# A graph stage's last part moved into its second walk, and a sort beside the walks spread to three stages a body from the end of the first walk on

## The chip, the core and the metric

The kernel runs as one program on one core of a Trainium2 chip. The metric is the device time of one execution in microseconds (us). The median of three executions of the kernel before is 5021.78 us (5019.63 to 5026.38).

## The reference, cut to what matters

```python
def gat_layer(h, W, al, ar, b, src, dst, residual):      # 6250 nodes, 106250 edges, 4 heads of 64
    feat = (h @ W).reshape(n_nodes, 4, 64)
    el, er = (feat * al).sum(-1), (feat * ar).sum(-1)
    e = leaky_relu(el[src] + er[dst], 0.2)
    ex = exp(e - segment_max(e, dst)[dst])
    rst = segment_sum(ex[:, :, None] * feat[src], dst) / segment_sum(ex, dst)
    if residual:
        rst = rst + h.reshape(n_nodes, 4, 64)
    return elu(rst + b).reshape(n_nodes, 256)

h = gat_layer(layernorm(x), W1, al1, ar1, b1, src, dst, residual=False)
h = gat_layer(h, W2, al2, ar2, b2, src, dst, residual=True)
x = x + h                                   # 6250 x 256
x = x + expert_ffn(layernorm(x))            # routed by a third attention layer
```

The third attention layer has a list of its own: 131072 edges drawn over 8192 nodes, and 4 heads of 4 numbers. Its scores pick two of four experts for each node. Both edge lists are inputs, so the kernel has to sort them by target on the chip.

## The kernel before, in words

**Layout.** Nodes are ranked by their number of edges and stand in 50 tiles of 128, one node on each partition. Edges are grouped by target into units of 32 slots, and a unit is used four slots at a time. One such use is a *step*: four gathers on POOL (`gather`, line 558), each bringing one row of 264 numbers per partition from a table in HBM into ring buffer s, then scoring, weighing and summing. Four steps are a *body*, and a *walk* over all steps of a layer has 58 bodies here in each of the two graph layers.

**Stages.** Up to about 568 us: load x, normalise it and project it, and sort the first list (`ordering`, `sort`, `steps`, `slots`). From 568 to 1943 us the first walk (`walk("gnn1")`), from 1943 to 3147 the second (`walk("gnn2")`). From 3147 to 3377 a loop over the 25 pairs of tiles, called `fin2`. After that the steps and slots of the expert list, a projection loop (`projf`), the third walk beside the experts' products (3697 to 4775), and the mixing of the experts' outputs.

**What DVE does in a body** (`walk`, line 1402). For each step: score the gathered rows (lines 1463 to 1479; the first of these, line 1463, waits for the gathers), weigh them (line 1486, one operation of 1040 numbers a partition; it frees the ring buffer), let TensorE sum the four products (line 908), rescale the running sum of the tile (line 1495) and add TensorE's sum to it (line 1502). The score of the next step is interleaved with this. What comes between add and next score is the side work of the body: `beside(t)` and, in the first walk, `slot`.

**The slot of the first walk** (lines 1416 to 1438). A tile whose edges are done is finished in the next body: each body carries one such finish, for the tile that the step list names (`finished`), spread over its four steps. Step 0: divide, add the bias, take the minimum with 0. Step 1: after ScalarE's exponential, the elu (line 1428). Step 2: wait for the scatter of the slot before (`hold` on `slot_out`), copy the tile's node indices (line 1431), clear the sum, and copy the finished features into `big2` (line 1434), where the second layer's residual finds them. TensorE projects them with W2. Step 3: copy the target scores and give the slot to POOL. POOL's `slot_write` (line 602) scatters the row into the second layer's table. It is issued one body later, behind the four gathers of that body's step 0:

```python
for s in range(STEPS):
    if s == 1 and written is not None:
        slot_write(written + 1)
    ...
    for r in range(ROUNDS):
        gather(c["ring"][s][:, r, :], table[L], ...)
```

Engines and queues work in the order in which the program was written; an operation starts when its own semaphores allow it and the one ahead of it on the engine has been issued. Gathers into ring buffer s wait until DVE has weighed that buffer's last rows. SP loads, a body ahead, the index lists (`idx`), places and tile numbers (`tid`) of the steps. DVE reads the tile numbers into registers with `value_load`, since they choose the column of the running sum: four a body, and a fifth for `finished` in the first walk.

**Beside the walks.** The first walk begins with 40 bodies in 8 turns of 5 that carry a histogram of the expert list; then come the ranks and places of that list (1450 to 1532 us), and the remaining 18 bodies as a loop with nothing beside them but the slot. The second walk begins with 39 bodies, written out one by one, each with four stages of a bitonic sort of the expert list's keys on DVE (`sort`, line 1201, 154 stages, most of them two comparisons of 128x512 or the like), one stage per step; the other 19 bodies are a loop.

**`fin2`** (`aggregate`, line 1658, and `tiles_loop`, line 619). For each tile of the second layer's sums: divide, add the residual from `big2`, add the bias, elu (exponential on ScalarE), add x, which POOL gathered by the tile's node numbers, and scatter the result to `x2` in HBM in the nodes' own order.

## Time and profile before

| | before |
|---|---|
| median of the runs | 5021.78 us |
| the profiled execution's own time | 5015.53 us |
| its span | 5013.7 us |
| POOL busy, of the span | 3125.6 us, 62% |
| DVE busy | 3117.7 us, 62% |
| PE busy (matmuls) | 2613.9 us, 52% |
| ACT busy | 800.1 us, 16% |
| granted TensorE clock, mean | 0.74 of full speed |

The profile comes from one execution, and the span is the time from its first to its last instruction. Busy is the time in which an engine executes something; register loads, branches and the issuing of DMAs are not counted. POOL's time is nearly all the issuing of row gathers: 2736 of them in the walks, 0.965 us each on average. No engine is busy for two thirds of the time, so the shares alone tell little; the stages have different limits. Rows of groups give the busy time, the mean of one instruction in ns, and the idle time ahead of them with what ended it: "<-issue" means that the engine waited for nothing but its own instruction stream (register loads and branches among it), "<-DMA ring<-table,idx" that it waited for gathered rows.

### The profile page before, as it was taken

Reading aid. Unit: us, or ns where it says so; the run is one execution under the profiler, and the core shown is the slowest. Engines: PE = TensorE matmul, PEld = TensorE weight load, DVE = VectorE, ACT = ScalarE, POOL = GpSimd, SP = SyncE. Lnnn points to the kernel's source line nnn. Section 1 sums busy time; section 2 is a strip of 40 time slices with the busy share of each in tenths; the row PEclk is TensorE's granted clock in tenths of the full one; section 3 lists DMA queues with packets and bytes.
Section 4 is the critical chain, followed back from the end, with each engine's and each line's share of the span. In section 5 each row is a group of like instructions: output and inputs, shape, how many; then the busy total and the mean of one; then the engine's idle time right before and its main releaser. Section 6 shows DMA issues by size and latency. Waiting matters only on the chain. (4 is left out here: it accounts for less than half of the span.)

```text
span 5013.7 us, 71099 instructions
## 1 busy us (share of the span) xinstructions
PE 2613.9 (52%) x11994; PEld 1967.2 (39%) x11996; DVE 3117.7 (62%) x11046; ACT 800.1 (16%) x2548; POOL 3125.6 (62%) x3214
## 2 busy tenths in 40 slices
PE   5500265666655554555555555001379999999300
PEld 4300144444434343333333333001257777777200
DVE  8899477777776666888888555653533333333354
ACT  2100011111111110000000000000234444444100
POOL 1131677777765776777777777445467777777722
PEclk9755578777777777777877777555579999999655
DMA  3000344344433444444443444212112222222134
GB/s 99 27 3 6 69 103 105 104 104 105 102 84 80 107 106 85 106 106 103 105 101 99 109 109 105 58 56 60 34 31 38 35 37 36 37 35 37 23 113 150
DMA packets 302918, 377.84 MB, mean 75 GB/s; under 512 B 181383, under 2 KB 214024, under 8 KB 302788
## 3 DMA queue, kind: packets, MB, share of 16 engines
q0 software_dynamic: 136432, 298.94, 26.1%
q1 hardware_dynamic: 144752, 44.72, 3.9%
q10 hardware_dynamic: 21604, 32.98, 1.8%
q14 instruction: 114, 0.93, 0.1%
q8 instruction: 16, 0.26, 0.0%
HBM read 318.88 MB, written 57.65 MB: 75 GB/s over the span
## 5 line engine op out<-in xcount | busy, mean ns | idle before, releaser
L558 POOL DMA_INDIRECT ring<-table,idx x2736 | 2639.9, 965 | 943.3 <-issue 813.7
L908 PE MATMUL bank<-prod,ident 128*128 128x260 f32 x3712 | 1320.0, 517 | 1136.7 <-DVE prod L1486 1133.7
L908 PEld LDWEIGHTS bank<-prod,ident 128*128 128x128 f32 x3712 | 906.3, 256 | 1489.0 <-issue 1317.0
L1463 DVE TENSOR_TENSOR zbuf<-ring,er 128x16 f32<-128x16 f32 x684 | 121.2, 177 | 1143.1 <-DMA ring<-table,idx 759.4
L1486 DVE TENSOR_TENSOR prod<-ring,bank 128x1040 f32<-128x1040 f32 x464 | 571.3, 1231 | 2.5 <-issue 0.4
L1037 PE MATMUL bank<-region 128*128 128x256 f32 x1600 | 436.7, 420 | 73.8 <-ACT region L784 73.8
L670 ACT ACTIVATE bank<-escore 128x20 f32<-128x20 f32 x464 | 88.5, 191 | 2020.0 <-DVE escore L1476 2011.8
L1037 PEld LDWEIGHTS bank<-region 128*128 128x128 f32 x1600 | 313.3, 206 | 169.7 <-ACT region L784 91.1
L1028 PE MATMUL bank<-big,region 128*128 (+1 forms) x3200 | 376.5, 279 | 5.0 <-DVE row_f L1629 5.0
L1028 PEld LDWEIGHTS bank<-big,region 128*128 128x128 f32 x3200 | 367.0, 194 | 22.9 <-issue 22.9
L886 PE MATMUL bank<-ident,region 128*50 128x128 f32 x2 | 0.8, 410 | 488.2 <-DVEq L1278 488.2
L1502 DVE TENSOR_TENSOR big<-big,bank 128x260 f32 x464 | 194.2, 419 | 95.2 <-PE bank L908 94.1
L1099 DVE TENSOR_TENSOR region<-iota_b,region 128x1024 bf16<-128x1024 bf16 x464 | 220.4, 526 | 36.2 <-PE bank L845 27.8
L1495 DVE TENSOR_TENSOR big<-big,bank 128x260 f32 x464 | 197.1, 425 | 30.4 <-issue 2.6
L784 ACT ACTIVATE region<-bank,b1cols 128x128 f32<-128x128 f32 x800 | 212.7, 411 | 7.0 <-PE bank L1028 4.0
L562 POOL DMA_INDIRECT gnn_order<-region x50 | 57.6, 1152 | 217.3 <-DVEq L1174 202.4
L886 PEld LDWEIGHTS bank<-ident,region 128*50 128x50 f32 x2 | 0.2, 118 | 488.8 <-DVEq L1278 488.8
L670 ACT ACT_TABLE_LOAD x108 | 138.6, 1283 | 300.8 <-issue 298.9
L558 POOL DMA_INDIRECT region<-gnn_sorted,gnn_nodes x50 | 48.1, 961 | 198.1 <-issue 198.1
L562 POOL DMA_INDIRECT result<-prod,gi x50 | 51.2, 1024 | 170.0 <-DVE prod L1872 162.4
L670 ACT ACTIVATE eprob<-escore 128x20 f32<-128x20 f32 x220 | 48.1, 219 | 638.6 <-DVE escore L1476 635.8
L1038 PE MATMUL bank<-b2rows,ones_row 1*128 1x256 f32 x400 | 149.0, 454 | 0.0
(338 smaller groups left out, 3708.6 us busy)
## 6 DMA issues: line engine op xcount, KB each, us to landing
ring<-table,idx POOLq DMA_INDIRECT x2736
expert_outputs<-region ACTq DMA_DIRECT2D x100, 256.0 KB
region<-expert_outputs SPq DMA_DIRECT2D x50, 512.0 KB, 4.2
idx<-gnn_slots SPq DMA_DIRECT2D x472, 2.0 KB
table<-row ACTq DMA_DIRECT2D x50, 132.0 KB
big<-in_x SPq DMA_DIRECT2D x5, 1280.0 KB, 11.4
region<-in_L_ffn_W SPq DMA_DIRECT2D x2, 2048.0 KB, 12.3
place<-gnn_steps SPq DMA_DIRECT2D x240, 0.0 KB
```

Source lines behind the costliest of these rows:

```text
L558: pool.indirect_dma_start(tile, None, tab, bass.IndirectOffsetOnAxis(ap=index.bitcast(U32), axis=0)).then_inc(sem, 16)
L670: act.activation(to[s][:, :, :], escore[s][:, :, :], ACT.Exp).then_inc(S(f"walk_probs{s}"), 1)
L784: a = act.activation(hT[e][:, f, :], bank[e][:, f * P:(f + 1) * P], ACT.Gelu, bias=b1cols[:, e * FCH + f:e * FCH + f + 1])
L908: m = pe.matmul(bank[s % 2][:, 0:w], ident[:, :], prod[s % 2][:, r, :], start=(r == 0), stop=(r == ROUNDS - 1))
L1028: m = pe.matmul(bank[e][:, f * P:(f + 1) * P], w1_sb[:, e, h, f * P:(f + 1) * P], big2[:, bass.ds(k * DIM + h * P, P)], start=(h == 0), st ...
L1037: pe.matmul(y, hT[e][:, f, :], w2_sb[:, e, f, :], start=(f == 0), stop=False)
L1038: pe.matmul(y, ones_row[:, :], b2rows[:, e, :], start=False, stop=True).then_inc(S("expert_out"), 1)
L1099: V.tensor_tensor(to, iota_b[:, 0:n, :].unsqueeze(1).to_broadcast(shape), value[:, c].rearrange("p (j u) -> p j u", u=NEAR).unsqueeze(2).t ...
L1463: m = mine.put(V.tensor_tensor(zbuf[:, :, :], rg[s][:, :, w:w + 4], er[:, hc].unsqueeze(1).to_broadcast([P, ROUNDS, HEADS]), ALU.add))
L1486: V.tensor_tensor(pr, rg[s][:, :, 0:w].rearrange("p r (h d) -> p r h d", h=HEADS), probs[s][:, 0:ROUNDS, :].unsqueeze(3).to_broadcast([P, ...
L1495: return mine.put(V.tensor_tensor(tot, tot, probs[t % STEPS][:, ROUNDS, :].unsqueeze(2).to_broadcast([P, HEADS, d + 1]), ALU.mult))
L1502: V.tensor_tensor(total(t), total(t), part, ALU.add).then_inc(S("walk_added"), 1)
```

## The change

- The loop `fin2` goes, with `aggregate`. The second walk gets a slot of its own, `last_slot`: each body finishes one tile. Step 0: divide, add from `big2`, minimum with 0. Step 1: elu after ScalarE's exponential, then wait for the scatter of the slot before, wait for x, and add x into the row buffer. Step 2: copy the node indices and give the slot to POOL. POOL scatters the row to `x2` in the next body, behind its first four gathers, as in the first walk; three scatters are left after the walk.
- x must therefore lie by rank: `ranked_x` gathers its 50 tiles on POOL right after the first list's ordering, and ScalarE stores them by chunks of five tiles to `x_ranked` in HBM. In the second walk SP loads one tile of it (128 KB) per body, after DVE has used the last one.
- The first walk's copy into `big2` becomes an add of the second layer's bias.
- The expert list's sort gives three stages a body, at steps 1 to 3, in place of four. It begins in 12 bodies of the first walk, taken out of that walk's last loop and written out, and goes on in the first 40 bodies of the second walk (39 before).
- The projection loop's first gather is asked for ahead of the expert list's steps and slots. Two pairs of semaphores of the gates become one pair.

```diff
+            def ranked_x():
+
+                for n in range(TILES):
+                    h, j = (n // RANKED_TILES) % 2, n % RANKED_TILES
...
+                    if j == 0 and n >= 2 * RANKED_TILES:
+                        pool.wait_ge(S(f"ranked_x_out{h}"), 16 * (n // (2 * RANKED_TILES)))
+                    gather(x_got[h][:, j * DIM:(j + 1) * DIM], t["x"], nodes["gnn"][:, n, 0:1], S(f"ranked_x_in{h}"))
...
-        SORT_BODIES = -(-(17 * 18 // 2 + 1) // STEPS)
+        SORT_EARLY = 12
+        SORT_BODIES = -(-(17 * 18 // 2 + 1) // (STEPS - 1)) - SORT_EARLY
...
+                def load_x(k):
+                    hold(sp, S("walk_tid_in0"), (done + k) * 16 + 32)
+                    q = sp.value_load(tid[0][0:1, 2:3], min_val=0, max_val=TILES)
+                    if not isinstance(k, int):
+                        hold(sp, S("slot_x_used"), k)
+                    sp.dma_start(slot_x_got, x_ranked.rearrange("(n p) w -> n p w", p=P)[bass.ds(q, 1), :, :].rearrange("n p w -> (n p) w")).then_inc(S("slot_x_in"), 16)
...
                 with sp.Fori(0, n) as k:
...
+                    if L == "gnn2":
+                        load_x(k + 1)
...
                         if s == 1 and written is not None:
-                            slot_write(written + 1)
+                            slot_write(written + 1 if L == "gnn1" else done + written + 2)
...
-            tiles_loop("fin2", t["x"], x2_dram, tmp, ahead=1)
             sources("ffn")
...
+                def last_slot(k, s, q, mine):
...
+                    if s == 1:
+                        dve.wait_ge(S("slot_exp"), done + k + 2)
+                        mine(V.scalar_tensor_tensor(slot_x, slot_neg, -1.0, slot_x, ALU.add, ALU.max))
+                        hold(dve, S("slot_out"), (done + k) * 16 + 32)
+                        dve.wait_ge(S("slot_x_in"), k * 16 + 16)
+                        V.tensor_tensor(row[0][:, 0:DIM], slot_x, slot_x_got, ALU.add).then_inc(S("slot_x_used"), 1)
+                    if s == 2:
+                        dve.wait_ge(S("slot_x_used"), k + 1)
+                        mine(V.tensor_copy(gi[0][:, :], home[:, at(1)]))
+                        dve.sem_inc(S("slot_index"), 1)
...
-                        mine(V.tensor_copy(big2[:, at(DIM)], slot_x))
+                        mine(V.tensor_tensor(big2[:, at(DIM)], slot_x, vecs[:, 5, :], ALU.add))
...
-                            if s == 0 and L == "gnn1":
+                            if s == 0 and on_pe:
                                 finished[t // STEPS] = dve.value_load(tid[0][0:1, 2:3], min_val=0, max_val=TILES)
...
+                    ffn_sort.append(sort("ffn"))
+                    for k in range(SORT_EARLY):
+                        body([HIST_BODIES + k], lambda t: next(ffn_sort[0], None) if t % STEPS else None)
+                    at = HIST_BODIES + SORT_EARLY
                 if L == "gnn2":
 
-                    stages = sort("ffn")
                     for k in range(SORT_BODIES):
-                        body([k], lambda t: next(stages, None))
+                        body([k], lambda t: next(ffn_sort[0], None) if t % STEPS else None)
                     at = SORT_BODIES
...
-            first_gather("fin2", "gnn")
-            with dve.Fori(0, PAIRS) as k:
-                line.enter(k, 2 * 8)
-                by_turns([aggregate("fin2", k, i, vecs[:, 5, :], True) for i in range(2)])
...
+            first_gather("projf", "ffn")
             steps("ffn")
             slots("ffn")
-            first_gather("projf", "ffn")
```

How instructions now stand on DVE, in a body of the second walk between the score of step 2 (its last operation, `top`) and the weighing of that step (`prod`); `region` holds the sort's keys, `vecs` the slot's features, `row` the row to be scattered. Before:

```order
L1476 TENSOR_TENSOR escore<-top,tmax 128x4
L1479 TENSOR_TENSOR top<-tmax 128x4
L1224 TENSOR_TENSOR region<-region 128x512
L1225 TENSOR_TENSOR region<-region 128x512
L1463 ISA
L1463 TENSOR_TENSOR zbuf<-ring,er 128x16
L1486 TENSOR_TENSOR prod<-ring,bank 128x1040
```

And now (another stage of the sort, so its comparisons have another shape):

```order
L1534 TENSOR_TENSOR escore<-top,tmax 128x4
L1537 TENSOR_TENSOR top<-tmax 128x4
L1257 TENSOR_TENSOR region<-region 128x256x2
L1258 TENSOR_TENSOR region<-region 128x256x2
L1462 REGISTER_ALU
L1463 SCALAR_TENSOR_TENSOR vecs<-vecs 128x256
L1466 TENSOR_TENSOR row<-vecs 128x256
L1521 ISA
L1521 TENSOR_TENSOR zbuf<-ring,er 128x16
L1544 TENSOR_TENSOR prod<-ring,bank 128x1040
```

Between the stage of the sort and the next step's score now stand the elu and the add into the row buffer, with their three waits.

The same on POOL, the second walk and what follows it; a loop's body stands between its UNCONDITIONAL_BRANCH and COMPARE_AND_BRANCH. Before, the walk is a loop of 16 gathers, and `fin2` follows, the gathers and scatters of x among it:

```order
L616 UNCONDITIONAL_BRANCH
L616 ISA
L181 REGISTER_ALU
L558 DMA ring<-table,idx 128x264 x16
L616 REGISTER_ALU
L616 COMPARE_AND_BRANCH
L558 DMA ring<-in_x,gi_in 128x256 x2
...
L562 DMA x<-ring,gi 6400x256 x2
...
L558 DMA region<-ffn_sorted,ffn_nodes 128x32 x50
```

And now, from the third body of the walk on:

```order
L633 UNCONDITIONAL_BRANCH
L633 ISA
L181 REGISTER_ALU
L572 DMA ring<-table,idx 128x264 x4
L181 ISA
L576 DMA x<-row,gi 6529x256
L572 DMA ring<-table,idx 128x264 x12
L633 ISA
L633 COMPARE_AND_BRANCH
...
L572 DMA region<-ffn_sorted,ffn_nodes 128x32 x50
```

One scatter stands behind the first four gathers of each body, and what is left out behind the loop is three more scatters; then come the expert list's gathers.

## Rows read from the trace of the kernel before

**Rows 1.** Stretches: start:end, length, busy us (x instructions) by engine, clock.

```profile
1532.00:1899.00 367.00, 207.58 (x646) 150.31 (x646) 242.65 (x848) 56.94 (x169) 274.96 (x288) 0.75 0.44 105
1943.00:2766.00 823.00, 444.26 (x1248) 304.10 (x1248) 676.64 (x1996) 29.75 (x156) 623.91 (x627) 0.77 0.43 104
2766.00:3126.00 360.00, 203.06 (x576) 141.09 (x576) 206.85 (x721) 13.73 (x72) 272.24 (x288) 0.76 0.44 108
```

**Rows 2.** Groups of DVE instructions, 1532 to 1899 us: first walk's loop.

```profile
L1463 DVE TENSOR_TENSOR zbuf<-ring,er 128x16 f32<-128x16 f32 x67 | 11.6, 173 | 70.1 <-issue 70.1
L1424 DVE TENSOR_TENSOR vecs<-vecs 128x256 f32<-128x256 f32 x17 | 7.5, 440 | 0.6
L1434 DVE COPY big<-vecs 128x256 f32 x17 | 4.8, 282 | 0.0
```

**Rows 3.** Timeline of DVE: the first weighing of three bodies of the second walk.

```profile
1943.13 1.23 DVE L1486 TENSOR_TENSOR prod<-ring,bank 128x1040 f32<-128x1040 f32 x1
2765.81 1.24 DVE L1486 TENSOR_TENSOR prod<-ring,bank 128x1040 f32<-128x1040 f32 x1
3125.99 1.23 DVE L1486 TENSOR_TENSOR prod<-ring,bank 128x1040 f32<-128x1040 f32 x1
```

**Rows 4.** Groups of DVE instructions, 1943 to 2766 us: second walk beside the sort.

```profile
L1463 DVE TENSOR_TENSOR zbuf<-ring,er 128x16 f32<-128x16 f32 x157 | 27.8, 177 | 90.8 <-issue 78.2 <-DMA ring<-table,idx 11.8
L1502 DVE TENSOR_TENSOR big<-big,bank 128x260 f32 x156 | 65.4, 419 | 27.6 <-PE bank L908 26.6
L1224 DVE TENSOR_TENSOR region<-region 128x512 f32<-128x512 f32 x105 | 72.1, 687 | 0.5
```

**Rows 5.** Groups of DVE instructions, 2766 to 3126 us: second walk after the sort.

```profile
L1463 DVE TENSOR_TENSOR zbuf<-ring,er 128x16 f32<-128x16 f32 x72 | 12.7, 176 | 109.3 <-DMA ring<-table,idx 60.7 <-issue 48.5
L1502 DVE TENSOR_TENSOR big<-big,bank 128x260 f32 x72 | 30.3, 421 | 29.3 <-PE bank L908 29.3
```

**Rows 6.** Groups of POOL instructions, 1943 to 2766, then 2766 to 3126 us.

```profile
L558 POOL DMA_INDIRECT ring<-table,idx x627 | 624.6, 996 | 199.3 <-issue 185.7 <-DVE prod L1486 12.1 <-DMA idx<-gnn_slots 1.5
...
L558 POOL DMA_INDIRECT ring<-table,idx x288 | 272.2, 945 | 87.7 <-issue 86.2 <-DVE prod L1486 0.9 <-DMA idx<-gnn_slots 0.6
```

**Rows 7.** Timeline: start of the tile loop, first gather of the next stage.

```profile
3146.73 0.21 DVE L1590 COPY gi_in<-gnn_nodes 128x1 int32<-128x1 int32 x2 [0.32 <-DVE big L1502]
...
3377.62 0.99 POOL L558 DMA_INDIRECT region<-ffn_sorted,ffn_nodes  x1 [2.22 <-issue]
```

**Rows 8.** Timeline of a body of the first walk's loop.

```profile
1877.64 1.24 DVE L1486 TENSOR_TENSOR prod<-ring,bank 128x1040 f32<-128x1040 f32 x1
...
1884.80 0.98 POOL L562 DMA_INDIRECT table<-row,gi  x1 [0.30 <-issue]
...
1885.84 0.42 DVE L1428 SCALAR_TENSOR_TENSOR vecs<-vecs 128x256 f32<-128x256 f32 x1
...
1894.06 0.42 DVE L1502 TENSOR_TENSOR big<-big,bank 128x260 f32 x1 [1.35 <-PE bank L908]
```

**Rows 9.** Timeline of a body of the first walk beside the histogram.

```profile
758.08 1.23 DVE L1486 TENSOR_TENSOR prod<-ring,bank 128x1040 f32<-128x1040 f32 x1
...
767.57 0.41 DVE L1428 SCALAR_TENSOR_TENSOR vecs<-vecs 128x256 f32<-128x256 f32 x1
...
769.75 0.98 POOL L562 DMA_INDIRECT table<-row,gi  x1 [0.30 <-issue]
...
772.42 0.15 DVE L1431 COPY gi<-home 128x1 int32 x1 [0.61 <-DMA table<-row,gi]
```

**Rows 10.** Timeline of SP, 290 to 480 us, beside the first list's sort.

```profile
299.55 0.38 SPq L428 DMA_DIRECT2D gnn_nodes<-gnn_order  x1
478.20 0.32 SPq L433 DMA_DIRECT2D gnn_sorted<-region  x1
```

**Rows 11.** Page, part 6, DMA issues: KB each, us to landing.

```profile
big<-in_x SPq DMA_DIRECT2D x5, 1280.0 KB, 11.4
```

**Rows 12.** Groups of DVE instructions, 302 to 400 us, with POOL idle.

```profile
L1224 DVE TENSOR_TENSOR region<-region 128x512 f32<-128x512 f32 x62 | 42.9, 692 | 2.1
```

More of the change, by code:

```diff
@@ L41 @@
 PLACE_TILES = 5
+RANKED_TILES = 5
 GROUP = CHUNKS * P
@@ L604, in slot_write @@
                     hold(pool, S("slot_index"), k)
-                    scatter(table["gnn2"], gi[0][:, :], row[0][:, :], S("slot_out"))
-                if L == "gnn1":
+                    scatter(table["gnn2"], gi[0][:, :], row[0][:, :], S("slot_out")) if L == "gnn1" else scatter(x2_dram, gi[0][:, :], row[0][:, 0:DIM], S("slot_out"))
+                if L != "ffn":
                     for k in range(2):
@@ L610, in walk @@
                         gathers(k + 2, k)
-                    slot_write(pool.value_load(counts["gnn"][0:1, 3:4], min_val=1, max_val=MAX_STEPS // STEPS - 1))
-                    slot_write(n)
-                    slot_write(n + 1)
-                    hold(pool, S("slot_out"), n * 16 + 32)
+                    if L == "gnn1":
+                        slot_write(pool.value_load(counts["gnn"][0:1, 3:4], min_val=1, max_val=MAX_STEPS // STEPS - 1))
+                        slot_write(n)
+                        slot_write(n + 1)
+                        hold(pool, S("slot_out"), n * 16 + 32)
+                    else:
+                        for j in range(3):
+                            slot_write(done + n + j)
+                        hold(pool, S("slot_out"), (done + n) * 16 + 48)
                 else:
@@ L649, in _ @@
             ordering("gnn")
+            ranked_x()
             sources("gnn")
+            for h in range(2):
+                pool.wait_ge(S(f"ranked_x_out{h}"), 16 * TILES // (2 * RANKED_TILES) + 16 * h)
             for i in range(2):
@@ L681, in roots @@
                     act.activation(rstd[i][:, 0:1], mv[i][:, 1:2], ACT.Sqrt, bias=eps_col[:, :]).then_inc(tile_sem("std", i), 1)
-            def exponentials(name, k):
-                for i in range(2):
-                    act.wait_ge(tile_sem("neg", i), tile_base(name, "neg") + (k + 1))
-                    act.activation(tmp2[i][:, :], tmp2[i][:, :], ACT.Exp).then_inc(tile_sem("exp", i), 1)
             def copies(name, k):
@@ L736, in _ @@
                     roots1(c + 2)
+            for c in range(TILES // RANKED_TILES):
+                h = c % 2
+                act.wait_ge(S(f"ranked_x_in{h}"), 16 * RANKED_TILES * (c // 2 + 1))
+                act.dma_start(x_ranked.rearrange("(n p) w -> p n w", p=P)[:, c * RANKED_TILES:(c + 1) * RANKED_TILES, :],
+                              x_got[h].rearrange("p (n w) -> p n w", w=DIM)).then_inc(S(f"ranked_x_out{h}"), 16)
+            act.dma_start(x_ranked[SLOTS:SLOTS + P, :], x_got[1][:, 0:DIM]).then_inc(S("ranked_x_out1"), 16)
             act.wait_ge(S("list_counts_ready"), list_base("gnn", "counts_ready") + 1)
@@ L771, in _ @@
             walk("gnn2")
-            with act.Fori(0, PAIRS) as k:
-                exponentials("fin2", k)
             projection("projf", roots)
```

113 lines of the change are left out of this document (40 added, 73 removed).

## The prediction

> **What bounds the kernel now.** I read the stretches first, then who waits for what in each. [Rows 1] give busy time by stage. In the two graph walks POOL is busy three quarters of each stretch and DVE 57 to 82%, and which of the two is busier does not say which sets the pace; the waits do. A body of a walk is four steps, each with four row gathers on POOL and one weighing (line 1486) on DVE. In the first walk's loop without side work a body takes 367 / 17 = 21.6 us, and DVE's wait before a step's first operation is all "issue" (its own sequencer: register loads and the branch), none of it for gathered rows [rows 2]: DVE sets the pace. In the second walk with the sort beside it, 39 bodies run from 1943.13 to 2765.81 [rows 3], 21.1 us each, and DVE waits for rows 11.8 us in all, 0.3 us a body [rows 4]: DVE again. In the rest of that walk the sort is over: 18 bodies to 3125.99 [rows 3], 20.0 us each, with 60.7 us of waiting for rows [rows 5], 3.4 us a body; POOL sets the pace with 16 x (0.945 + 0.30) = 19.9 us [rows 6]. After the walk comes a loop that is on the path alone: from the first copy of its indices at 3146.73 to the next stage's first gather at 3377.62 [rows 7] it takes **230.9 us**.
>
> So the question is what the loop's work costs inside bodies whose bound is DVE.
>
> **The change part by part.** Sum against the profiled execution: span 5013.7, its own time 5015.5, which is 6.2 us under the median of the runs shown, 5021.8.
>
> 1. The loop goes: **-230.9**. What takes its place at the end: a last slot after the walk. From the last add on, DVE's part is about the 4.0 us of a slot (worked out below) and some waits; then POOL's scatter, 0.30 + 0.98 us, and its landing. The landing took 1.7 us in [rows 9] (scatter ends at 770.73, DVE's copy goes on at 772.42). Sum 7 to 8, taken as **+8**, bounds 5 and 14 (a second scatter waited for).
>
> 2. What a slot costs DVE. Bodies with a slot and no sort: 242.65 / 17 = 14.3 us busy; without slot: 206.85 / 18 = 11.5 [rows 1], so 2.8 us. To that its own sequencer's time: the issue waits are 70.1 / 17 = 4.1 us with a slot [rows 2] and 48.5 / 18 = 2.7 without [rows 5]; of the 1.4 between them some is only counted elsewhere in the body without slot, as waiting for rows, so I take 1.2. Together 4.0 (lower bound 2.8). Upper bound: 21.6 against 20.0 - 3.4 = 16.6, 5.0, which is too much, since part of the 3.4 hides register loads that DVE needs in any case. The second walk's slot differs: no clearing, no copy into the big array, no end-of-body copy, but an add of x, and waits for three semaphores; I count these as equal. **4.0 us**.
>
> 3. What the sort costs DVE. Busy time a body with four stages, 676.64 / 39 = 17.35, less 11.5 [rows 1], times 39, over 154 stages: 1.48 us a stage (the rest of the rise in DVE's total is covered). The work only moves: 36 stages to the first walk, 118 stay, three a body instead of four.
>
> 4. Second walk, 40 bodies with sort. 21.1, less the 0.3 of waiting for rows, less one stage 1.5, plus a slot 4.0, and 0.3 of the wait for PE that four stages hid (29.3 / 18 = 1.6 us a body without sort [rows 5], 26.6 / 39 = 0.7 with four [rows 4]): **23.6**. Bounds: 22.0, POOL's 17 operations of 0.996 + 0.30 [rows 6], if all the rest were covered; 25.5 with the upper price of the slot and the stall of part 5. Before, 39 bodies at 21.1.
>
> 5. Second walk, the 17 further bodies up to the last. They become what the first walk's loop is, 21.6, plus a new stall. Step 1's new add writes the row buffer, and so waits for the scatter of the slot before. POOL issues that scatter after the next body's first four gathers, and those wait for DVE's weighing of step 0. In [rows 8] weighing ends at 1878.88, the scatter ends at 1885.78, and with the landing of [rows 9], 1.7 us with DVE's own start in it, DVE could go on at about 1887.4; it has finished the operation before the add at 1886.26. So DVE would stand some 1.1 us, and I take half of it as standing in place of a wait for PE later in the body. **22.1**, bounds 21.3 (POOL, 17 x 1.25 [rows 6]) and 22.7. Behind this wait on DVE stand the weighing of step 2 and all of step 3, and behind them POOL's gathers for the next body. Before: 20.0. In the sorted bodies a stage of 1.48 us lies ahead of the add, which is longer than the stall, so it is priced at nothing there; it comes back if POOL falls behind (rival 1).
>
> 6. First walk, 12 bodies with three stages: 21.6 + 3 x 1.48, + 0.2 for building the keys, - 1.3 since a stage now stands ahead of the last add, which waited 1.35 us for PE [rows 8], - 0.4 for the branch that code written out lacks: **24.5**. Bounds 22.0 (POOL as above) and 26.3 (no cover).
>
> 7. First walk, copy into the big array becomes an add of the bias: a copy of 256 took 0.28 us, an add of that size 0.44 [rows 2], so + 0.16 in the 46 other bodies, on DVE: **+7**.
>
> 8. At nothing: the 50 gathers of x by rank, on POOL ahead of the sorted lists' gathers, with 11 stores that ACT issues. From the node table's load at 299.55 to the sorted keys' store at 478.20 [rows 10] POOL has nothing to do, 179 us; 50 gathers at 0.96 + 0.30 are 63 us, and even with a store of a chunk as long as the 11.4 us of the load of twice its size [rows 11] two buffers give ten chunks in about 110. Without that cover the price would be those 63 to 110 us. SP's load of x a body (128 KB) holds SP until DVE's add, but the index lists behind it are asked for a body ahead; ACT's exponential follows step 1 as in the first walk.
>
> Sum: second walk 40 x 23.6 + 17 x 22.1 = 1319.7 against 3125.99 - 1943.13 = 1182.9, +136.8; its last body +1.5; first walk 12 x (24.5 - 21.6) = +34.8 and +7; -230.9 + 8. In all **-42.8 us**, 4972.7 for the profiled execution, and with the 6.2 us **4979** for the median.
>
> A rule weighed against this: gathers took 0.996 us beside the sort and 0.945 without it [rows 6], while DVE's comparisons of 128x512 took 0.687 us with POOL gathering [rows 4] and 0.692 with POOL idle [rows 12]. By these rows the second engine lengthens POOL's operations and not DVE's, and POOL's 22.0 us stay under DVE's 23.6: no term. The Trainium skill's "GPSIMD Engine Reference", Key points, says that GpSimd shares its SBUF interfaces with VectorE and meets contention with instructions that have two SBUF inputs, which the added adds are; read as a cost to both engines it is rival 4.
>
> **The rivals.**
> 1. *The scatter comes late in the sorted bodies too.* POOL would lag behind DVE as it does with the histogram beside the walk: there the weighing of step 0 ends at 759.31, the scatter starts at 769.75 and has landed at 772.42, 13.1 us on, when DVE passed the operation before the add at 767.98 [rows 9]. Now that wait stands in step 1 and not in step 2. At 2.5 us in 40 bodies: +100, 5079, **slower**. It decides from 42.8 / 40 = 1.1 us a sorted body. Against: POOL's 22.0 is below DVE's 23.6, so a lag can't build up. Chance 0.07.
> 2. *The slots fill holes.* DVE's added work lies in waits, POOL sets the pace at 22.0 in all sorted bodies: 40 x -1.6 and 12 x -2.5 more, 4885. For: the second walk had holes of 3.4 us; against: only where no sort ran. Chance 0.10.
> 3. *Nothing is covered.* Upper bounds of parts 4 and 6, half of it: about 40 x 1.0 and 12 x 1.0 on top, 5031: no change, or a little slower. Chance 0.10.
> 4. *DVE is stretched by contention* as POOL was, 5% of some 19 busy us, 1 us in 58 bodies: +58, 5037, slower. Against it the two rows of comparisons. Chance 0.03.
> 5. *The change doesn't do what it says*, if the walk's 58 bodies had to grow for the sort: 40 + 12 + 1 = 53 is the new least, below 58. No chance worth naming.
>
> **How the numbers follow.** The forecast has 0.70. Its own range comes from the sorted body, 23.6 +- 0.9 over 40, and the early ones, +- 1 over 12: some 4940 to 5015. To hold 8 in 10 it takes in rival 3 and goes part of the way to rival 2: **4915 to 5035**. Chances, with 0.2% (about 10 us) as what a measurement of this kernel can tell from no change: most of the forecast (0.66) and rival 2 are faster, 0.76; the forecast's upper edge and half of rival 3 are the same, 0.10; the rest slower, 0.14.
>
> **What would show it.** After: no loop between the second walk and the next stage, some 8 us there; the second walk's bodies at 23.6 and 22.1, the first walk's early ones at 24.5; DVE's waits for rows near nothing in both walks; in the sorted bodies no wait before the add into the row, in the plain ones about 1 us. A wait for the scatter of more than 1 us in the sorted bodies, POOL waiting for nothing there, or a first walk that starts later would prove a step wrong.

## The result and the profile after

The changed kernel takes **4968.38 us** (median of four runs, 4964.56 to 4973.01) against 5024.08 us of the kernel before, run beside it: a ratio of **0.989** (95% interval 0.9873 to 0.9908), 55.7 us less. The forecast was 4979 in a range of 4915 to 5035, and "faster" at 0.76. Between the two profiled executions the difference is smaller, 4971.2 against 5013.7 us of span: -42.5. The profiled one of before was a quick execution of its kernel, and that of after the slowest of its four.

The page of the changed kernel, span and busy time:

```profile
span 4971.2 us, 70687 instructions
...
PE 2703.6 (54%) x11994; PEld 2018.2 (41%) x11996; DVE 3123.5 (63%) x10966; ACT 804.4 (16%) x2557; POOL 3132.7 (63%) x3221
```

DVE's and POOL's busy time hardly moved; PE's rose by 90 us, with a granted clock of 0.72 of full speed on average against 0.74. What moved is where the work lies. The weighings that begin the first walk's early bodies, its last six, the second walk, its 18 bodies after the sort, and its last body:

```profile
1528.58 1.24 DVE L1544 TENSOR_TENSOR prod<-ring,bank 128x1040 f32<-128x1040 f32 x1
...
1812.53 1.24 DVE L1544 TENSOR_TENSOR prod<-ring,bank 128x1040 f32<-128x1040 f32 x1
...
1966.45 1.23 DVE L1544 TENSOR_TENSOR prod<-ring,bank 128x1040 f32<-128x1040 f32 x1
...
2931.62 1.24 DVE L1544 TENSOR_TENSOR prod<-ring,bank 128x1040 f32<-128x1040 f32 x1
...
3310.70 1.24 DVE L1544 TENSOR_TENSOR prod<-ring,bank 128x1040 f32<-128x1040 f32 x1
```

Twelve early bodies at 23.7 us, 40 sorted bodies at 24.1 and 17 further ones at 22.3. With [rows 3] the second walk up to its last body takes 1344.25 us against 1182.86: +161.4. It begins 23.3 us later. Where `fin2` stood, the end of the last body (L1560) is followed by the last slot, the last scatter (L576) and the next stage's first gather (L572), 8.05 us behind the add:

```profile
3326.82 0.42 DVE L1560 TENSOR_TENSOR big<-big,bank 128x260 f32 x1 [1.28 <-PE bank L941]
...
3331.98 0.95 POOL L576 DMA_INDIRECT x<-row,gi  x1 [6.87 <-DVEq L1470]
...
3335.29 0.98 POOL L572 DMA_INDIRECT region<-ffn_sorted,ffn_nodes  x1 [2.36 <-DMA x<-row,gi]
```

From the last body's first weighing to that gather it is 24.6 us; before it was 3377.62 - 3125.99 = 251.6 [rows 3, 7]. So +23.3 + 161.4 - 227.0 gives -42.3. Up to the third walk another 5.0 us go (from that gather to the walk's first weighing 313.9 us, 318.9 before), and its end is 4.8 us longer.

The groups of DVE by what ended the wait ahead of them, in the 40 sorted bodies (1966.5 to 2931.6 us):

```profile
L1544 DVE TENSOR_TENSOR prod<-ring,bank 128x1040 f32<-128x1040 f32 x160 | 197.4, 1234 | 6.3 <-issue 0.4
...
L1560 DVE TENSOR_TENSOR big<-big,bank 128x260 f32 x160 | 67.2, 420 | 19.8 <-PE bank L941 18.6
...
L1521 DVE TENSOR_TENSOR zbuf<-ring,er 128x16 f32<-128x16 f32 x161 | 28.0, 174 | 154.4 <-issue 144.9 <-DMA ring<-table,idx 6.4 <-DMA tid<-gnn_steps 3.0
...
L1466 DVE TENSOR_TENSOR row<-vecs 128x256 f32<-128x256 f32 x40 | 17.2, 430 | 9.8 <-DVE vecs L1463 6.3 <-DMA x<-row,gi 3.5
```

And behind the sort (2931.6 to 3310.7 us, 17 bodies):

```profile
L1560 DVE TENSOR_TENSOR big<-big,bank 128x260 f32 x68 | 28.7, 421 | 30.0 <-PE bank L941 30.0
...
L1521 DVE TENSOR_TENSOR zbuf<-ring,er 128x16 f32<-128x16 f32 x69 | 12.1, 175 | 73.5 <-issue 73.5
...
L1466 DVE TENSOR_TENSOR row<-vecs 128x256 f32<-128x256 f32 x17 | 7.2, 426 | 17.8 <-DMA x<-row,gi 17.8
```

And POOL in the 40 sorted bodies:

```profile
L572 POOL DMA_INDIRECT ring<-table,idx x647 | 639.8, 989 | 276.9 <-issue 178.2 <-DVE prod L1544 97.8 <-DMA idx<-gnn_slots 0.9
L576 POOL DMA_INDIRECT x<-row,gi x39 | 38.1, 978 | 11.9 <-DVE prod L1544 10.4 <-issue 1.5
```

The reader sees what sets the pace. POOL now waits 108 us for DVE beside the sort, where it waited 12.1 before [rows 6]; before, neither engine waited much for the other there. DVE hardly waits for gathered rows any more (6.4 us in 40 bodies, 3.9 of them where the walk starts; none in the 17, where [rows 5] had 60.7). Its largest wait is its own sequencer, 3.6 us a sorted body and 4.3 a plain one, against 2.0 beside the four stages of before [rows 4]. The wait for the slot's scatter, ahead of the add into the row buffer, is 1.05 us in the plain bodies and 0.09 in the sorted ones.

Two questions are open after this: what the spread of the sort brings, and what a stage or a slot costs at the place where it stands.

### The profile page after: what moved, and what is told of

Same layout as the page of the kernel before. It is cut to its first block, busy times and chain, and to the rows that moved or that the text cites. A ratio compares the mean times of both kernels' runs of the same rounds, so it can differ in the third digit from the quotient of the medians.

```text
span 4971.2 us, 70687 instructions
## 1 busy us (share of the span) xinstructions
PE 2703.6 (54%) x11994; PEld 2018.2 (41%) x11996; DVE 3123.5 (63%) x10966; ACT 804.4 (16%) x2557; POOL 3132.7 (63%) x3221
## 4 chain that ended last, share of the span: by engine, by line
DVE 31%; issue 27%; POOL 17%; DVEq 8%; DMA 8%; PE 8%; SPq 1%; POOLq 0%; ACT 0%; ACTq 0%
POOL ring L572 15%; PE bank L941 6%; DVE prod L1544 5%; DVEq L1515 5%; DMA result<-prod,gi 2%; POOL region L572 2%; DMA ring<-table,idx 2%; DVE region L1257 1%; DVE region L1258 1%; DMA ring<-x,gi_in 1%; DVE escore L1533 1%; DVE big L1560 1%; DVE tmax L1530 1%; DVE zbuf L1524 1%; DVE zbuf L1521 1%
## 5 line engine op out<-in xcount | busy, mean ns | idle before, releaser
L572 POOL DMA_INDIRECT ring<-table,idx x2736 | 2643.0, 966 | 1045.8 <-issue 787.4
L941 PE MATMUL bank<-prod,ident 128*128 128x260 f32 x3712 | 1416.4, 547 | 1217.0 <-DVE prod L1544 1216.3
L941 PEld LDWEIGHTS bank<-prod,ident 128*128 128x128 f32 x3712 | 961.4, 272 | 1610.3 <-issue 1417.1
L1560 DVE TENSOR_TENSOR big<-big,bank 128x260 f32 x464 | 194.8, 420 | 69.5 <-PE bank L941 68.2
L576 POOL DMA_INDIRECT gnn_order<-region x50 | 57.7, 1154 | 216.8 <-DVEq L1207 201.9
L576 POOL DMA_INDIRECT result<-prod,gi x50 | 52.6, 1052 | 173.0 <-DVE prod L1874 165.4
L1257 DVE TENSOR_TENSOR region<-region 128x512 f32<-128x512 f32 x210 | 146.3, 697 | 4.2
L1258 DVE TENSOR_TENSOR region<-region 128x512 f32<-128x512 f32 x210 | 143.8, 685 | 0.0
```

Source lines behind the costliest of these rows:

```text
L572: pool.indirect_dma_start(tile, None, tab, bass.IndirectOffsetOnAxis(ap=index.bitcast(U32), axis=0)).then_inc(sem, 16)
L941: m = pe.matmul(bank[s % 2][:, 0:w], ident[:, :], prod[s % 2][:, r, :], start=(r == 0), stop=(r == ROUNDS - 1))
L1257: line.put(V.tensor_tensor(b[:, :, 0, :], a[:, :, 0, :], a[:, :, 1, :], ALU.min))
L1560: V.tensor_tensor(total(t), total(t), part, ALU.add).then_inc(S("walk_added"), 1)
```

## The experiments

Each kernel ran beside the kernel before, and its ratio to it is given. The changed kernel's is 0.9890.

| kernel | median us | before us | ratio (95%) |
|---|---|---|---|
| slot_only | 4994.93 | 5027.58 | 0.9928 (0.9914 to 0.9941) |
| spread_only | 5042.91 | 5027.58 | 1.0032 (1.0020 to 1.0044) |
| early_scatter | 4961.28 | 5027.58 | 0.9867 (0.9852 to 0.9882) |
| two_stages | 4939.78 | 5027.58 | 0.9825 (0.9812 to 0.9839) |
| early_two | 4935.20 | 5029.16 | 0.9814 (0.9801 to 0.9828) |
| early_two_ends | 4916.61 | 5029.16 | 0.9776 (0.9762 to 0.9789) |
| stage_behind | 4914.15 | 5029.16 | 0.9769 (0.9756 to 0.9783) |
| covered | 4871.33 | 5029.16 | 0.9688 (0.9675 to 0.9701) |
| copy_no_bias | 4978.30 | 5024.70 | 0.9902 (0.9886 to 0.9917) |
| double_load | 5009.89 | 5024.70 | 0.9964 (0.9951 to 0.9978) |

DVE's time in a body, worked out from all its rows between the first weighings of the bodies (us a body; "issue 0" and "issue 3" are the waits for its own sequencer behind the weighing of step 0 and of step 3; short gaps are left out):

| second walk, stages a body | body | busy | issue 0 | issue 3 | PE | scatter | rows |
|---|---|---|---|---|---|---|---|
| before, 4 | 21.09 | 17.34 | 0.13 | 1.89 | 0.68 | - | 0.21 |
| before, 0 | 20.14 | 11.49 | 0.24 | 2.39 | 1.65 | - | 3.56 |
| spread_only, 3 | 20.91 | 15.91 | 1.04 | 1.93 | 0.52 | - | 0.68 |
| slot_only, 4 | 25.44 | 19.66 | 1.22 | 2.51 | 0.54 | 0 | 0 |
| changed kernel, 3 | 24.13 | 18.31 | 1.19 | 2.45 | 0.46 | 0.09 | 0.06 |
| changed kernel, 0 | 22.30 | 13.89 | 1.19 | 3.13 | 1.77 | 1.04 | 0 |
| two_stages, 2 | 22.91 | 16.90 | 1.19 | 2.39 | 0.65 | 0.18 | 0.04 |
| early_scatter, 0 | 21.21 | 13.89 | 1.21 | 3.13 | 1.38 | 0 | 0.03 |
| early_two, 2 | 22.78 | 16.91 | 1.19 | 2.39 | 0.64 | 0 | 0.04 |
| early_two_ends, 2 | 22.34 | 16.85 | 1.22 | 2.50 | 0.18 | 0 | 0.04 |
| stage_behind, 3 | 23.08 | 18.36 | 0.11 | 2.45 | 0.55 | 0 | 0.02 |
| covered, 3 | 22.12 | 18.45 | 0.12 | 1.15 | 0.29 | 0.42 | 0.04 |

**The two halves of the change by themselves.** The slot without the spread:

```diff
-        SORT_EARLY = 12
-        SORT_BODIES = -(-(17 * 18 // 2 + 1) // (STEPS - 1)) - SORT_EARLY
+        SORT_EARLY = 0
+        SORT_BODIES = -(-(17 * 18 // 2 + 1) // STEPS) - SORT_EARLY
...
-                        body([k], lambda t: next(ffn_sort[0], None) if t % STEPS else None)
+                        body([k], lambda t: next(ffn_sort[0], None))
```

> The changed kernel with the sort as it was before: none in the first walk, four stages a body in the first 39 bodies of the second walk. Theory (DVE with its sequencer sets the pace in every body, but the first stages of a body take the place of its waits for PE and for the scatter): the 12 early bodies fall from 23.7 to 21.5 us (-26), the 39 sorted bodies of the second walk take 25.4 to 25.8 in place of 24.1 (+48 to +60 with one sorted body fewer); 15 to 35 us slower than the change, about 4985 to 5003. Rival (a stage costs DVE the same wherever it stands): within 6 us of the change, 4962 to 4975. Second rival (the spread is what made the slot affordable): over 5020.

And the spread without the slot, put into the kernel before:

```diff
-        SORT_BODIES = -(-(17 * 18 // 2 + 1) // STEPS)
+        SORT_EARLY = 12
+        SORT_BODIES = -(-(17 * 18 // 2 + 1) // (STEPS - 1)) - SORT_EARLY
...
-                    stages = sort("ffn")
                     for k in range(SORT_BODIES):
-                        body([k], lambda t: next(stages, None))
+                        body([k], lambda t: next(ffn_sort[0], None) if t % STEPS else None)
```

> The kernel before, with only the sort's spread: 12 early bodies with three stages in the first walk, 40 with three in the second; the tile loop stays. Theory: first walk +24 us; in the second walk the bodies can't get below POOL's 16 x 1.29 = 20.7, so they fall from 21.1 to about 20.8, -11; together 10 to 15 us slower than before, 5034 to 5039. Rival (the spread pays by itself): 10 us or more faster than before, below 5014.

The slot alone came as its theory said; the spread alone cost a little more than its 10 to 15 us. The slot alone brings 36 us (0.9928), the spread alone costs 16 (1.0032), and together they bring 55: the spread turns from a cost of 16 us into a gain of 19 once the slot is there. The spread_only profile shows why it costs without the slot (second walk beside the sort, DVE and POOL):

```profile
L1505 DVE TENSOR_TENSOR big<-big,bank 128x260 f32 x160 | 67.2, 420 | 22.5 <-PE bank L909 20.9
...
L1466 DVE TENSOR_TENSOR zbuf<-ring,er 128x16 f32<-128x16 f32 x160 | 28.1, 175 | 149.8 <-issue 118.6 <-DMA ring<-table,idx 31.1
...
L559 POOL DMA_INDIRECT ring<-table,idx x641 | 633.7, 989 | 204.1 <-issue 190.3 <-DVE prod L1489 12.4 <-DMA idx<-gnn_slots 1.5
```

Busy time falls by 1.43 us a body, and the body gets only 0.18 us shorter: 0.95 comes back as "issue" and 0.47 as a wait for rows. The second is what the theory had named: POOL waits for DVE only 12.4 us in those 40 bodies, so it is near its own pace of 16 x (0.99 + 0.30) = 20.6 us. The first it had not named. The issue wait comes back at one place, behind the weighing of step 0. Before, a stage stood there, and the tile numbers of steps 2 and 3 were loaded into registers while it ran (first fence, the kernel before); without it DVE stands idle meanwhile (second fence, spread_only):

```profile
2444.13 0.16 DVE L1479 TENSOR_TENSOR top<-tmax 128x4 f32 x1
2444.21 0.69 DVE L1224 TENSOR_TENSOR region<-region 128x512 f32<-128x512 f32 x1
2444.81 0.68 DVE L1225 TENSOR_TENSOR region<-region 128x512 f32<-128x512 f32 x1
2445.65 0.17 DVE L1463 TENSOR_TENSOR zbuf<-ring,er 128x16 f32<-128x16 f32 x1 [0.16 <-issue]
```

```profile
2446.65 0.16 DVE L1482 TENSOR_TENSOR top<-tmax 128x4 f32 x1
2448.18 0.18 DVE L1466 TENSOR_TENSOR zbuf<-ring,er 128x16 f32<-128x16 f32 x1 [1.36 <-issue]
```

With the slot there is nothing left to uncover: in slot_only the wait behind step 0 is 1.22 us although a stage stands there, for the slot's operations stand between that stage and the loads. So the fourth stage, taken away there, gives back 25.44 - 24.13 = 1.31 us of its 1.35 of work.

**The scatter's place.** In the second walk POOL issues it ahead of step 0's gathers:

```diff
-                        if s == 1 and written is not None:
+                        if s == (1 if L == "gnn1" else 0) and written is not None:
```

> The changed kernel with the second walk's scatter issued ahead of step 0's gathers in POOL's body, not behind them. Theory (the plain bodies stand 0.96 us each for the scatter, half to all of it on the path): 8 to 16 us faster than the change, 4952 to 4960, and no wait for the scatter left ahead of the add into the row. Rival (the wait only moves to PE's sum or to the gathers, which now come one issue later): within 4 us of the change, 4964 to 4972.

11.6 us by the ratios (0.9867 against 0.9890; the intervals overlap, so the size is uncertain). The profile is plainer: in the 17 plain bodies the wait for the scatter is gone, the wait for PE falls too, and a body takes 21.2 us in place of 22.3. The rival falls. The second walk as a whole is 23 us shorter (1321.0 in place of 1344.2), of which the two profiled executions keep 10.6: the end of the walk is 4.2 us longer (28.8 in place of 24.6), and the mixing of the experts' outputs, from its first scatter to the end of the program, 10.0 (211.2 in place of 201.2). No edit of the experiments touches that last stage, and it took 198 to 212 us in the twelve profiled executions; why it varies stays open.

```profile
L1560 DVE TENSOR_TENSOR big<-big,bank 128x260 f32 x68 | 28.6, 420 | 23.8 <-PE bank L941 23.5
...
L1466 DVE TENSOR_TENSOR row<-vecs 128x256 f32<-128x256 f32 x17 | 7.2, 425 | 4.5 <-DVE vecs L1463 4.5
```

**A thinner sort.**

```diff
-        SORT_EARLY = 12
-        SORT_BODIES = -(-(17 * 18 // 2 + 1) // (STEPS - 1)) - SORT_EARLY
+        SORT_EARLY = 17
+        SORT_BODIES = -(-(17 * 18 // 2 + 1 - (STEPS - 1) * SORT_EARLY) // 2)
...
-                        body([k], lambda t: next(ffn_sort[0], None) if t % STEPS else None)
+                        body([k], lambda t: next(ffn_sort[0], None) if t % 2 else None)
```

> The changed kernel with the sort spread thinner: three stages in 17 early bodies, two (behind steps 1 and 3) in 52 bodies of the second walk. Theory (a body's first stages take the place of waits): second walk 52 x 23.3 + 5 x 22.3 = 1323 against 1344, first walk +11; 5 to 12 us faster than the change, 4956 to 4963. Rival (a stage costs the same everywhere): within 4 us of it, 4964 to 4972.

33 us faster by the ratios, where 5 to 12 were expected: the cause that the theory named, its size three times too small. The second walk up to its last body took 1303 us (1323 expected) and began 2 us later than in the changed kernel (11 expected). With the slot there, a body takes 22.3 us without a stage, 22.9 with two, 24.1 with three and 25.4 with four. The first two stages are 3.0 us of work and lengthen the body by 0.6; the third and fourth cost 1.2 and 1.3, which is nearly all of their work (1.4 each). The first two stand where DVE waited: for PE 1.1 us less, for the scatter 0.9, for the sequencer 0.7. The last need not come from the stages: the plain bodies are a loop and have its branch, and the written-out bodies wait 2.4 to 2.5 us there whether they hold two, three or four stages.

Then both together, and the same with the stages at steps 0 and 3 in place of 1 and 3 (`t % STEPS in (0, 3)`):

> Early scatter and the thinner sort (two stages behind steps 1 and 3 in 52 bodies of the second walk) together. Theory (the two gains are of different waits: the sorted bodies with two stages still stand 0.18 us for the scatter, the five plain ones 1 us): 52 x 0.18 + 5 x 1.1 = 15 us, less what comes back as a wait for PE, so 5 to 12 us faster than the thinner sort alone, 4928 to 4935. Rival (the first stage of a body already covered the scatter): as the thinner sort alone, 4937 to 4943.

> As early_two, but the two stages stand at steps 0 and 3 in place of 1 and 3. In the kernel before DVE waited 0.13 us a body for its own register loads behind step 0, in the spread-only kernel, with no stage there, 1.04, in the changed kernel 1.19. Rival (a stage at step 0 hides the register loads): 52 x 1.0 = 50 us faster than early_two, 4880 to 4890. Theory (the stage stands ahead of the slot's first operations, whose waits on each other hold DVE's sequencer until they are done, and only then come the register loads, so nothing is hidden): within 8 us of early_two, 4924 to 4942.

The first came to 5.5 us less than the thinner sort (0.9814 against 0.9825, intervals overlapping, the lower edge of the theory). The second fell between its two theories, 19 us faster. The waits tell which part of the theory was short: issue behind step 0 stayed at 1.22 us, so a stage *ahead* of the slot's operations hides no register load, as in slot_only. What fell is the wait for PE ahead of the add, 33.1 to 9.1 us in 52 bodies, which the theory had not counted (early_two, then early_two_ends):

```profile
L1560 DVE TENSOR_TENSOR big<-big,bank 128x260 f32 x208 | 87.4, 420 | 34.3 <-PE bank L941 33.1
```

```profile
L1560 DVE TENSOR_TENSOR big<-big,bank 128x260 f32 x208 | 87.8, 422 | 12.0 <-PE bank L941 9.1
```

**The stage behind the slot's operations.** With the early scatter and three stages a body, at steps 0, 1 and 3 (the first walk's early bodies are changed in the same way):

```diff
-                        if beside is not None and t:
+                        if beside is not None and t and not behind:
                             beside(t - 1)
                         if on_pe and t:
                             slot(*place_of(t - 1), finished[(t - 1) // STEPS], mine)
+                        if beside is not None and t and behind:
+                            beside(t - 1)
...
-                        body([k], lambda t: next(ffn_sort[0], None) if t % STEPS else None)
+                        body([k], lambda t: next(ffn_sort[0], None) if t % STEPS != 2 else None, True)
```

> Early scatter, three stages a body as in the changed kernel (12 and 40 bodies), but at steps 0, 1 and 3, and the stage behind the slot's operations of that step, not ahead of them. Theory (now the stage runs while the sequencer loads the registers of step 2): the sorted bodies lose 1.0 us of waiting, 52 x 1.0 = 52 us less than early_scatter's 4961, 4905 to 4920. Rival (the register loads are not what DVE waits for there): within 5 us of early_scatter, 4956 to 4966.

As expected: 4914, issue behind step 0 from 1.18 to 0.11 us, the body from 24.0 (early_scatter) to 23.1. The same place in the changed kernel, and here, with the loads of DVE's sequencer at that place behind it (count; shortest, median and longest in ns; first and last start):

```profile
2429.70 0.33 DVE L1460 TENSOR_SCALAR vecs<-vecs 128x256 f32<-128x256 f32 x1
2431.22 0.17 DVE L1521 TENSOR_TENSOR zbuf<-ring,er 128x16 f32<-128x16 f32 x1 [1.19 <-issue]
```

```profile
2412.90 0.29 DVE L1460 TENSOR_SCALAR vecs<-vecs 128x256 f32<-128x256 f32 x1
2413.11 0.69 DVE L1257 TENSOR_TENSOR region<-region 128x512 f32<-128x512 f32 x1
2413.71 0.68 DVE L1258 TENSOR_TENSOR region<-region 128x512 f32<-128x512 f32 x1
2414.42 0.17 DVE L1521 TENSOR_TENSOR zbuf<-ring,er 128x16 f32<-128x16 f32 x1
...
L1515 DVEq TENSOR_LOAD <-tid x2: 303/304/305, 2413.0 to 2413.6; - x2
```

The same three stages and the same loads, in another order, and 1 us a body less. The Trainium skill's "Perfetto Trace Analysis", section "DVE / Act Engine Instruction (TENSOR_ADD, Activation, etc)", says that the sequencer, once it has pushed an instruction into the wait queue, is ready to fetch the next. The traces agree: the loads start at 2413.0 and 2413.6, while the comparisons execute from 2413.11 to 2414.39. In the changed kernel the first load starts at 2429.8, 0.1 us after the slot's last operation has started, and DVE has nothing else to do meanwhile.

**Three stages where the waits are.** As stage_behind, but at step 0 behind the slot, ahead of the last add (where DVE waits for PE), and behind the last add and the slot, where the next body's three register loads follow. The edit against stage_behind (the early bodies likewise):

```diff
                     if on_pe:
                         slot(*place_of(steps - 1), finished[(steps - 1) // STEPS], mine)
+                    if behind:
+                        next(ffn_sort[0], None)
...
-                        body([k], lambda t: next(ffn_sort[0], None) if t % STEPS != 2 else None, True)
+                        body([k], lambda t: next(ffn_sort[0], None) if t % STEPS in (0, 3) else None, True)
```

> As stage_behind, but the three stages stand behind the slot's operations of step 0, ahead of the last add, and behind the last add, where the next body's three register loads follow. Theory (the last place hides up to 1.4 of the 2.4 us that DVE waits there): the sorted bodies come down to POOL's 17 x 1.29 = 22 us and a little, (24.0 - 22.3) x 40 + (23.5 - 22.3) x 12 = 82 us less than early_scatter's 4961, 4870 to 4890, with DVE waiting for gathered rows again. Rival (the loads are held by the last add's own semaphore, not by the operations ahead): as stage_behind or slower, 4905 to 4925.

**4871.33 us, 0.9688 of the kernel before; by the ratios 101 us less than the changed kernel.** This is the fastest version found. Issue behind step 3 falls from 2.45 to 1.15 us, the sorted body to 22.1, the early bodies from 23.7 to 21.7. DVE is busy 18.45 of those 22.12 us. Here POOL's 17 operations take, with 0.30 between them, 17 x (0.99 + 0.30) = 21.9 us (1943.3 to 2828.1 us):

```profile
L572 POOL DMA_INDIRECT ring<-table,idx x642 | 633.0, 986 | 199.4 <-issue 189.5 <-DVE prod L1544 9.6 <-DMA idx<-gnn_slots 0.3
L576 POOL DMA_INDIRECT x<-row,gi x39 | 41.2, 1055 | 11.9 <-issue 11.3 <-DVE prod L1544 0.6
```

POOL waits for DVE only 10 us in 40 bodies; in the changed kernel it was 108. DVE still has no wait for rows: it waits for POOL at the scatter instead, 0.42 us a body. That part of the expectation named the wrong wait.

**Two prices by themselves.** The add of the bias in the first walk taken back, so that this kernel leaves out the second layer's bias:

```diff
-                        mine(V.tensor_tensor(big2[:, at(DIM)], slot_x, vecs[:, 5, :], ALU.add))
+                        mine(V.tensor_copy(big2[:, at(DIM)], slot_x))
```

> The changed kernel with the copy into the big array back in place of the add; the second layer's bias is left out. The prediction priced the add at +0.16 us in the 46 bodies without sort beside them, 7 us. Theory of the prediction: 7 us faster than the change, 4957 to 4965. Rival (the add is covered, since the first walk's bodies beside the histogram took 22.25 us with it and 22.30 without): within 4 us of the change, 4964 to 4976.

No gain: 0.9902 against 0.9890. The rival holds, the add costs nothing. And one register load more:

```diff
                                 finished[t // STEPS] = dve.value_load(tid[0][0:1, 2:3], min_val=0, max_val=TILES)
+                                if L == "gnn2":
+                                    dve.value_load(tid[0][0:1, 2:3], min_val=0, max_val=TILES)
```

> The changed kernel with one register load more a body in the second walk: the number of the finished tile is loaded twice, one load behind the other. Theory (DVE's sequencer is on the path, 0.6 us a load): 0.55 to 0.62 us in each of the 58 bodies, 32 to 36 us slower than the change, 5000 to 5010. Rival (POOL or PE sets the pace, the load fills a hole): within 8 us of the change, 4964 to 4980.

37 us slower by the ratios. The second walk up to its last body takes 1379.7 us against 1344.2, 0.62 us a body on average: a sorted body takes 24.88 us in place of 24.13, a plain one 22.62 in place of 22.30. DVE's waits for its sequencer, in the sorted and in the plain bodies (to be read against 144.9 and 73.5 of the changed kernel), grew by 0.56 and 0.52 us a body; in the plain ones 0.2 of that came off the wait for PE:

```profile
L1523 DVE TENSOR_TENSOR zbuf<-ring,er 128x16 f32<-128x16 f32 x161 | 28.2, 175 | 180.5 <-issue 167.4 <-DMA tid<-gnn_steps 6.9 <-DMA ring<-table,idx 6.1
...
L1523 DVE TENSOR_TENSOR zbuf<-ring,er 128x16 f32<-128x16 f32 x69 | 12.1, 175 | 82.4 <-issue 82.4
```

The parts of one load in the sequencer of the changed kernel (count; shortest, median and longest in ns) come to 0.52 us without the gaps between them:

```profile
L1515 DVEq TENSOR_LOAD <-tid x60: 301/304/312, 2957.4 to 3283.7; - x60
L1515 DVEq FUSED_REGOPS  x60: 190/190/211, 2957.7 to 3284.0; - x60
L1515 DVEq SEQ_ASSERT  x60: 23/23/33, 2958.0 to 3284.2; - x60
```

## Why the prediction was right, and where its steps were off

The sum said -42.8 us between profiled executions, and it was -42.5. Its main reason held: DVE with its sequencer sets the pace in the bodies that the slot went into. There POOL waits 108 us for DVE, and a load more on DVE's sequencer makes them longer (double_load). Of the sorted bodies before, "DVE again" was only half of it: POOL too waited no more than 0.3 us a body there [rows 6], which is why the spread alone could win so little. That the sum came within half a microsecond is luck: its terms missed by +21 us (sorted bodies), +3 (plain ones), -10 (early ones), -6 (the end) and -7 (the bias), and these cancel:

| step | predicted us | measured us |
|---|---|---|
| `fin2` gone, last slot and last body | -230.9 + 8 + 1.5 = -221.4 | -227.0 |
| sorted bodies of the second walk, 40 | 23.6 each | 24.1 each |
| plain bodies, 17 | 22.1 each | 22.3 each |
| early bodies, 12 | 24.5 each | 23.7 each |
| bias add, 46 bodies | +7 | 0 |
| gathers and stores of x by rank | 0 | 0 (the first walk's first weighing at 579.5, 580.2 before) |

- **Part 1** was right about the end: 8.05 us from the last add to the next gather, where 8 was taken. The last body itself was 5.6 us shorter than priced. The +1.5 was set on a last body of 20.4 us, and that one, before, had two waits for gathered rows in it; now there is none, and 3326.82 + 0.42 - 3310.70 = 16.5 us are left. Before:

```profile
3132.58 0.17 DVE L1463 TENSOR_TENSOR zbuf<-ring,er 128x16 f32<-128x16 f32 x1 [4.13 <-DMA ring<-table,idx]
...
3139.04 0.17 DVE L1463 TENSOR_TENSOR zbuf<-ring,er 128x16 f32<-128x16 f32 x1 [3.60 <-DMA ring<-table,idx]
...
3145.99 0.43 DVE L1502 TENSOR_TENSOR big<-big,bank 128x260 f32 x1 [1.03 <-PE bank L908]
```

- **Parts 2 to 4** made the sorted body 0.5 us too short. What they did not see are the two register loads behind step 0: before, they ran beside a stage and cost 0.13 us; in the changed kernel they cost 1.2. Which term takes the blame depends on the order in which the two halves are put in. With the spread first, "less one stage 1.5" gave back 0.18 us, since the loads lay open (0.95) and some waiting for rows came back (0.47); the slot then cost 24.13 - 20.91 = 3.2 us and not 4.0: 2.4 busy, 0.7 for the sequencer, 0.8 of short gaps and small waits, less 0.6 of waiting for rows that it filled. With the slot first, the slot cost 25.44 - 21.09 = 4.35 us: 2.3 busy, 1.7 for the sequencer (1.1 of it behind step 0) where 1.2 was taken, 0.7 of short gaps and small waits, less 0.35 of waiting for rows and PE; and the fourth stage gave back 1.31. The 0.3 that part 4 added for PE did not come either: that wait fell from 0.68 to 0.46.
- **Part 5** was right in kind and in the size of the wait: the predicted 1.1 us for the scatter is 1.04 in the plain bodies and 0.09 in the sorted ones. But it took half of the wait as covered, and early_scatter shows no such cover: with the wait gone a plain body is 1.09 us shorter. That it came out at 22.3 and not higher is due to the second walk's slot, which part 2 counted as equal to the first walk's: a plain body is busy 13.9 us on DVE, a body of the first walk's loop 14.3.
- **Part 6** overpriced the early bodies. Three stages add 4 us of busy time there, and the waits for PE (1.8 to 0.4) and for the sequencer (4.1 to 3.5) give 2.0 back, where the step counted 1.3 and 0.4. No row had shown the 0.4 for the branch; behind step 3 the written-out bodies wait 2.33 us where the loop before waited 2.98.
- **Part 7** put the add's longer time on DVE's path. It isn't: with a plain copy in its place the kernel is no faster. The bodies beside the histogram took 22.25 us each with the add, 22.34 with the copy in its place and 22.30 before. What covers it there was not tried apart.
- **Part 8** held: the first walk begins no later.

The rivals: the late scatter (1) did not come in the sorted bodies, 0.09 us. POOL did not set the pace (2); it does in "covered", where a body takes the 22 us that this rival had named. "Nothing is covered" (3) is refuted by the early bodies; the sorted ones went half the way to it, 24.1 where it had about 24.6. DVE was not stretched by 5% (4): the weighing of 1040 numbers took 1.234 us on average, and 1.23 to 1.24 before [rows 3]. The two comparisons of a stage read both inputs from SBUF, and together they took 1.385 us in place of 1.373 (the changed kernel, then the second comparison of before; its first is in [rows 4]):

```profile
L1257 DVE TENSOR_TENSOR region<-region 128x512 f32<-128x512 f32 x105 | 73.6, 701 | 0.5
L1258 DVE TENSOR_TENSOR region<-region 128x512 f32<-128x512 f32 x105 | 71.8, 684 | 0.0
```

```profile
L1225 DVE TENSOR_TENSOR region<-region 128x512 f32<-128x512 f32 x105 | 72.0, 686 | 0.0
```

The Trainium skill's "GPSIMD Engine Reference", Key points, names contention of GpSimd with VectorE instructions that have two SBUF inputs. By these rows it costs DVE at most 0.014 us a comparison here. POOL's gathers, 0.99 us beside the sort, are as long as in [rows 6].

The gap between the medians' 55.7 us and the profiles' 42.5 is the difference between single executions, as said at the top.

## What to carry to other kernels

Before a piece of work is moved into or out of a loop, list for every place in the body which wait ends there: the sequencer's register loads, another engine's sum, a transfer. A piece that waits for nothing is nearly free where it stands between such a wait's start and its end, and costs its full length elsewhere; here a body with the same three stages took 24.0 us (early_scatter) or 22.1 (covered) by their place alone. Put work that waits for nothing *behind* a chain of dependent operations and *ahead* of register loads, and when a thing is taken out of a full loop, look first at what it was covering.

## What the runs showed of the hardware that was not expected

- A register load is long for DVE's sequencer: its three parts come to 0.52 us, and one more of them in a body lengthened DVE's wait by 0.52 to 0.56 us. Behind a stage of 1.4 us two of them cost DVE 0.1 us, without it 1.0 to 1.2.
- TensorE's granted clock differed between kernels whose bodies carry the same matmuls. In the stretch beside the sort it was 0.77 before (21.1 us a body, [rows 1]), 0.76 in spread_only (20.9), 0.73 in covered (22.1), 0.67 in the changed kernel (24.1) and 0.65 in slot_only (25.4), as shares of full speed. The length of the body alone does not order it: double_load had 0.69 at 24.9 us, the plain bodies of the changed kernel 0.66 at 22.3. Within one plain body of the changed kernel the first eight matmuls took 3.83 us and the third eight 2.02: the two levels, 1.2 and 2.4 GHz. DVE's wait for PE beside the sort did not rise as the clock fell (0.68 before, 0.46 after); a stage stands ahead of the add there. What the lower clock costs elsewhere was not tried.

```profile
2932.99 3.83 PE L941 MATMUL bank<-prod,ident 128*128 128x260 f32 x8 [6.31 <-DVE prod L1544]
...
2943.09 2.02 PE L941 MATMUL bank<-prod,ident 128*128 128x260 f32 x8 [0.64 <-DVE prod L1544]
```

The stretches that the two clocks of the changed kernel come from, sorted and plain bodies (columns as in [rows 1]):

```profile
1966.50:2931.60 965.10, 512.06 (x1280) 344.59 (x1280) 732.43 (x2209) 47.18 (x200) 676.59 (x686) 0.67 0.41 102
2931.60:3310.70 379.10, 215.14 (x544) 147.59 (x544) 236.05 (x818) 20.05 (x85) 275.17 (x291) 0.66 0.45 108
```
